# A mixture-of-experts layer on one core: routed rows added to the output by indirect DMA instead of a combining stage

### Which function is being tuned?

```python
x = x + attention(_layernorm(x), ctx_1024, mask)            # per batch, 16 heads of 32
t = _layernorm(x).reshape(-1, 512)                          # 4096 tokens
scores = sigmoid(t @ w_gate.T)                              # 16 experts in 4 groups
group_scores = top_k(scores.reshape(T, 4, 4), 2)[0].sum(-1)
masked = where(expert in the best 2 groups, scores, -inf)
_, idx = top_k(masked, 4)
w = take_along_axis(scores, idx, axis=1)
weights = w / (w.sum(-1, keepdims=True) + 1e-06)
combine = (one_hot(idx, 16) * weights[..., None]).sum(1)    # [4096, 16], four nonzero in a row
g = silu(einsum('th,efh->tef', t, w1_e)); u = einsum('th,efh->tef', t, w3_e)   # F = 256
routed = einsum('tef,ehf,te->th', g * u, w2_e, combine)
shared = (silu(t @ w1_s.T) * (t @ w3_s.T)) @ w2_s.T         # 512 hidden values
x = x + routed + shared
```

### What does the change do?

`stage_combine` is gone. The routing stage runs the shared expert for all 16 batches, so `base` holds residual plus shared expert when it ends. `base` is now the output tensor itself, which gets 512 spare rows behind its 4096. The routing weights (16 per token) are stored beside each row of `xn2`, so a gathered row is 528 values long and brings its weights. In the expert stage VectorE scales each result row by the weight of its expert as it leaves PSUM, and GpSimd adds the 128 rows to the output by an indirect DMA with an add; places of a block that hold no token add to spare rows. An add waits for the one two before it, and at a change of expert also for the one just before it. The loads of the expert weights are issued by SyncE instead of GpSimd, up to seven blocks ahead. The gathered rows have 8 buffers instead of 4, and are loaded five blocks ahead instead of three. The diff, cut to its core:

```diff
+        weight_ready, weight_stored, spill_zeroed, spill_stored = (
+            sem(n) for n in ("weight_ready", "weight_stored", "spill_zeroed", "spill_stored"))
+        weight_rows = T["xn2"][:, :, 512:512 + E].rearrange("b (t p) e -> p (b t) e", p=P)
...
                 shared.transfers(sp, step)
+                if step == 4:
+                    sp.wait_ge(weight_ready, 1)
+                    sp.dma_start(weight_rows, weight[:]).then_inc(weight_stored, 16)
+                    sp.wait_ge(spill_zeroed, 1)
+                    sp.dma_start(T["spill"], spill[:]).then_inc(spill_stored, 16)
             sp.wait_ge(shared.base_stored, 16 * shared.count)
+            sp.wait_ge(weight_stored, 16)
+            sp.wait_ge(spill_stored, 16)
 
...
+            nc.gpsimd.memset(spill[:], 0.0).then_inc(spill_zeroed, 1)
...
+            nc.gpsimd.iota(adds_before[:].rearrange("p (q r) -> p q r", r=4), pattern=[[16, BLOCKS // 4], [0, 4]], base=0,
+                           channel_multiplier=0, allow_small_or_imprecise_dtypes=True).then_inc(made, 1)
...
-            link(v.tensor_tensor(weight[:], weight[:], weight_sum[:].rearrange("p (t o) -> p t o", o=1).to_broadcast([P, NT, E]),
-                                 ALU.mult))
+            v.tensor_tensor(weight[:], weight[:], weight_sum[:].rearrange("p (t o) -> p t o", o=1).to_broadcast([P, NT, E]),
+                            ALU.mult).then_inc(weight_ready, 1)
...
+                v.memset(table_f[:, 4, 0:1], 16.0)
                 link(v.tensor_tensor(table_f[:, 2, 1:BLOCKS], table_f[:, 1, 1:BLOCKS], table_f[:, 1, 0:BLOCKS - 1],
                                      ALU.not_equal))
+                dve.wait_ge(made, ROUTE_CONSTS)
+                link(v.scalar_tensor_tensor(out=table_f[:, 4, 1:BLOCKS], in0=table_f[:, 2, 1:BLOCKS], scalar=16.0,
+                                            in1=adds_before[:, 0:BLOCKS - 1], op0=ALU.mult, op1=ALU.add))
...
                         link(v.scalar_tensor_tensor(out=token_high[:], in0=tokens_ps[:, 0, 0:BLOCKS], scalar=float(P),
                                                     in1=token_of[:], op0=ALU.mult, op1=ALU.add))
-                        link(v.tensor_copy(plan["token"][:], token_high[:]))
+                        link(v.scalar_tensor_tensor(out=spare[:], in0=token_of[:], scalar=0.5, in1=spare_row[:],
+                                                    op0=ALU.is_lt, op1=ALU.mult))
+                        link(v.tensor_scalar(token_high[:], token_high[:], 1.0, None, ALU.subtract))
+                        link(v.tensor_tensor(spare[:], spare[:], token_high[:], ALU.add))
+                        link(v.tensor_scalar(plan["token"][:], token_high[:], 0.0, None, ALU.max))
+                        link(v.tensor_copy(plan["row"][:], spare[:]))
...
+        passed_on = sb("passed_on", [1, BLOCKS])
+        rows = sb("rows", [P, TURNS, D + HEADS])
...
-            def load_weights(b):
-
-                expert = entry(pool, 0, b, HEADS - 1)
-                slot = entry(pool, 1, b, WEIGHT_SLOTS - 1)
-                new = entry(pool, 2, b, 1)
-                free_at = pool.value_load(table[0:1, 3, bass.ds(b, 1)], min_val=1, max_val=BLOCKS)
-                if b >= WEIGHT_SLOTS:
-                    pool.wait_ge(down_ready, free_at)
-                for part, source in enumerate((T["w_high"], T["w_low"])):
-                    src = source[bass.ds(expert, 1), :, :].rearrange("a p w -> (a p) w")
-                    pool.dma_start(weights[:, part, bass.ds(slot * W, W)], src,
-                                   cond=new).then_inc(weights_loaded[b % TURNS], 16)
-
             def load_rows(b):
 
-                at_least(pool, turned, b - 3)
-                pool.indirect_dma_start(rows[:, b % 4, :], None, xn2_rows,
+                at_least(pool, result_ready, b - TURNS + 1)
+                pool.indirect_dma_start(rows[:, b % TURNS, :], None, xn2_rows,
                                         bass.IndirectOffsetOnAxis(ap=plan["token"][:, b:b + 1], axis=0),
-                                        bounds_check=keep["tiles"] * P - 1, oob_is_err=False).then_inc(rows_loaded[b % 4], 16)
-
-            for b in range(3):
+                                        bounds_check=keep["tiles"] * P - 1,
+                                        oob_is_err=False).then_inc(rows_loaded[b % TURNS], 16)
+
+            def add_result(b):
+
+                if 0 < b < 5:
+                    pool.wait_ge(stored[b - 1], 16)
+                elif b:
+                    apart = pool.value_load(table[0:1, 4, bass.ds(b, 1)], min_val=16, max_val=16 * (BLOCKS // 4))
+                    pool.wait_ge(stored[(b - 1) % 4], apart)
+                    nc.gpsimd.tensor_tensor(passed_on[:, b:b + 1], ident[0:1, 0:1], ident[0:1, 1:2], ALU.add)
+                    pool.wait_ge(stored[(b - 2) % 4], 16 * ((b - 2) // 4 + 1))
+                pool.wait_ge(result_ready, b + 1)
+                pool.indirect_dma_start(T["out"], bass.IndirectOffsetOnAxis(ap=plan["row"][:, b:b + 1], axis=0),
+                                        result[:, b % 4, :], None, bounds_check=keep["tiles"] * P + 4 * P - 1, oob_is_err=True,
+                                        compute_op=ALU.add).then_inc(stored[b % 4], 16)
+
+            pool.wait_ge(ident_ready, 1)
+            for b in range(5):
                 load_rows(b)
-            for b in range(WEIGHT_SLOTS):
-                load_weights(b)
             for b in range(BLOCKS):
-                if b + 3 < BLOCKS:
-                    load_rows(b + 3)
-                if b + WEIGHT_SLOTS < BLOCKS:
-                    load_weights(b + WEIGHT_SLOTS)
+                if b + 5 < BLOCKS:
+                    load_rows(b + 5)
+                if b >= 2:
+                    add_result(b - 2)
+            add_result(BLOCKS - 2)
+            add_result(BLOCKS - 1)
+            for turn in range(4):
+                pool.wait_ge(stored[turn], 16 * (BLOCKS // 4))
 
         @block.sync
         def _(sp):
-            def store(b, turn):
-                dst = sorted_y[bass.ds(b, 1)].rearrange("a p d -> (a p) d") if not isinstance(b, int) else sorted_y[b]
-                sp.wait_ge(result_ready, b + 1)
-                sp.dma_start(dst, result[:, turn, :]).then_inc(stored[turn], 16)
-
-            for b in range(4):
-                store(b, b)
-            with sp.Fori(1, BLOCKS // 4) as four:
-                for turn in range(4):
-                    store(4 * four + turn, turn)
-            for turn in range(4):
-                sp.wait_ge(stored[turn], 16 * (BLOCKS // 4))
+            def load_weights(b):
+
+                at_least(sp, up_ready, b - TURNS + 1)
+                expert = entry(sp, 0, b, HEADS - 1)
+                slot = entry(sp, 1, b, WEIGHT_SLOTS - 1)
+                new = entry(sp, 2, b, 1)
+                free_at = sp.value_load(table[0:1, 3, bass.ds(b, 1)], min_val=1, max_val=BLOCKS)
+                if b >= WEIGHT_SLOTS:
+                    sp.wait_ge(down_ready, free_at)
+                for part, source in enumerate((T["w_high"], T["w_low"])):
+                    src = source[bass.ds(expert, 1), :, :].rearrange("a p w -> (a p) w").bitcast(F32)
+                    sp.dma_start(weights[:, part, bass.ds(slot * W, W)].bitcast(F32), src,
+                                 cond=new, max_dma_last_dim=4096).then_inc(weights_loaded[b % TURNS], 16)
+
+            for b in range(BLOCKS):
+                load_weights(b)
...
+            def result_out(b, turn, times_stored):
+
+                expert = entry(dve, 0, b, HEADS - 1)
                 dve.wait_ge(down_ready, b + 1)
-                at_least(dve, stored[turn], 16 * nth)
-                nc.vector.tensor_copy(result[:, turn, :], down_ps[:, turn % 2, :]).then_inc(result_ready, 1)
...
-            def body(b, turn, fours, more=True):
+                at_least(dve, stored[turn % 4], 16 * times_stored)
+                nc.vector.tensor_scalar(result[:, turn % 4, :], down_ps[:, turn % 2, :],
+                                        rows[:, turn, bass.ds(D + expert, 1)], None, ALU.mult).then_inc(result_ready, 1)
...
-def stage_combine(nc, T, keep, plan, shared_w, batches):
...
 def program(nc, T):
     B, S, D = T["x"].shape
     NT = B * S // P
     BLOCKS = NT * TOP_K + HEADS
-    last = 2 * (4 * B // 16)
     T = dict(T)
-    T["xn2"] = nc.dram_tensor("xn2_rows", [B, S, D], F32).ap()
+    T["base"] = T["out"][0:B * S, :].rearrange("(b s) d -> b s d", b=B)
+    T["spill"] = T["out"][B * S:B * S + 4 * P, :].rearrange("(r p) d -> p r d", p=P)
+    T["xn2"] = nc.dram_tensor("xn2_rows", [B, S, D + HEADS], F32).ap()
     T["xn2_t"] = nc.dram_tensor("xn2_columns", [B, P, D // P, S], F32).ap()
     T["w_high"] = nc.dram_tensor("weights_high", T["w_experts"].shape, F32R).ap()
     T["w_low"] = nc.dram_tensor("weights_low", T["w_experts"].shape, F32R).ap()
-    T["base"] = nc.dram_tensor("base_rows", [B, S, D], F32).ap()
```

(114 more changed lines are left out.)

16 lines of the change are left out of this document (6 added, 10 removed).

### What did one profiled run look like?

One profiled execution on the slowest core, in us unless ns is written; L12 is line 12 of the kernel. 1 busy time (PEld: TensorE's weight loads), 2 busy tenths in 40 slices (PEclk: granted clock), 3 DMA queues, 4 the chain that ended last, 5 costly groups with the idle time before them and its releaser, 6 DMA issues. The chain is left out here.

```text
span 1869.0 us, 37873 instructions
## 1 busy us (share of the span) xinstructions
PE 1673.6 (90%) x11396; PEld 1368.8 (73%) x11397; DVE 1136.0 (61%) x1765; ACT 678.0 (36%) x1036; POOL 709.8 (38%) x891
## 2 busy tenths in 40 slices
PE   5888999999999975679859999999999999979891
PEld 5677777777777753669747888888888888868891
DVE  4767777777667764999713444444444444437775
ACT  4556656655666553111112222222222222222110
POOL 1343433443344433089112222222222222217776
PEclk9889999999999986889979999999999999999996
DMA  4455565455445555412135455655555555539987
GB/s 179 172 195 200 207 200 209 175 196 197 173 170 197 180 210 208 156 37 91 57 119 178 172 179 186 224 185 174 174 180 173 175 190 216 189 112 327 322 255 217
DMA packets 104520, 343.81 MB, mean 184 GB/s; under 512 B 12544, under 2 KB 14592, under 8 KB 99072
## 3 DMA queue, kind: packets, MB, share of 16 engines
q1 hardware_dynamic: 77216, 211.87, 31.8%
q0 software_dynamic: 27232, 131.09, 20.9%
HBM read 610.30 MB, written 132.12 MB: 397 GB/s over the span
## 5 line engine op out<-in xcount | busy, mean ns | idle before, releaser
L63 PE MATMUL up_ps<-expert_weights,rows_t 128*128 x1728 | 468.9, 409 | 10.6 <-DMA expert_weights<-weights_low 9.5
L63 PEld LDWEIGHTS up_ps<-expert_weights,rows_t 128*128 128x128 f32 x1728 | 305.3, 190 | 65.4 <-issue 14.8
L709 DVE TENSOR_TENSOR probs<-probs,bound 128x1024 f32<-128x1024 f32 x128 | 186.6, 1498 | 101.1 <-ACT probs L538 101.0
L1345 POOL DMA_INDIRECT rows<-xn_rows,token_of_place x144 | 145.5, 1011 | 223.3 <-PE rows_ps L1381 193.5
L63 PE MATMUL down_ps<-expert_weights,hidden_t 128*128 x864 | 222.6, 393 | 1.0 <-DVE hidden_t L1495 1.0
L63 PEld LDWEIGHTS down_ps<-expert_weights,hidden_t 128*128 128x128 f32 x864 | 158.9, 187 | 41.5 <-issue 1.3
L1576 POOL DMA_INDIRECT picked_rows<-sorted_y,place_of x128 | 146.4, 1143 | 71.8 <-issue 37.8
L295 POOL TENSOR_TENSOR expert_part_low<-expert_part,expert_part_high 128x1536 fp32r<-128x1536 f32 x36 | 140.6, 3904 | 71.6 <-ACT expert_part_high L573 71.6
L1451 ACT CAST rows_t<-rows_ps 128x512 fp32r<-128x512 f32 x144 | 84.5, 587 | 220.5 <-PE rows_ps L1381 220.5
L1491 DVE TENSOR_TENSOR hidden<-up_ps,silu_g 128x256 f32<-128x256 f32 x144 | 61.1, 425 | 155.8 <-ACT silu_g L1461 155.8
L300 POOL TENSOR_TENSOR o_t<-o_all,o_t 128x256 fp32r<-128x256 f32 x64 | 47.2, 737 | 265.6 <-ACT o_t L568 265.6
(11 more groups left out here) (186 smaller groups left out, 2675.3 us busy)
## 6 DMA issues: line engine op xcount, KB each, us to landing
expert_weights<-weights_high POOLq DMA_DIRECT2D x144, 1536.0 KB
expert_weights<-weights_low POOLq DMA_DIRECT2D x144, 1536.0 KB
sorted_y<-result SPq DMA_DIRECT2D x144, 256.0 KB, 2.0
expert_part<-in_w_experts SPq DMA_DIRECT2D x36, 768.0 KB, 6.0
weights_high<-expert_part_high SPq DMA_DIRECT2D x36, 768.0 KB, 3.3
weights_low<-expert_part_low SPq DMA_DIRECT2D x36, 768.0 KB, 4.0
ctx_in<-in_ctx_t SPq DMA_DIRECT2D x16, 512.0 KB, 4.0
x_in<-in_x SPq DMA_DIRECT2D x16, 512.0 KB, 6.0
```

What stands on the lines that cost most here:

```text
L63: instruction = nc.tensor.matmul(out, left, right, start=(first and n == 0 and k == 0), stop=(last and n == len(pairs) - 1 and k == 2))
L709: nc.vector.tensor_tensor(x, x, allowed, ALU.min).then_inc(masked, 1)
L1345: pool.indirect_dma_start(rows[:, b % 4, :], None, xn2_rows, bass.IndirectOffsetOnAxis(ap=plan["token"][:, b:b + 1], axis=0), bounds_check ...
```

### What were the times without the change?

| quantity | value |
|---|---|
| time, median of 3 runs | 1864.42 us |
| profiled execution, its own time | 1870.67 us |
| span of the profiled execution | 1869.0 us |
| TensorE (PE) busy | 1673.6 us, 90% |
| VectorE (DVE) busy | 1136.0 us, 61% |
| ScalarE (ACT) busy | 678.0 us, 36% |
| GpSimd (POOL) busy | 709.8 us, 38% |
| mean granted TensorE clock | 0.939 |
| attention stage, about | 0 to 740 us |
| routing stage, about | 740 to 975 us |
| expert stage, about | 975 to 1675 us |
| combining stage | 1675 to 1869 us |

### What was predicted before the run?

TensorE was taken to pace the expert stage, GpSimd's gathers with VectorE's sums to end combining. Span 1869 - 194 + 136 + 4 + 7 = 1822 us, times some 5 us lower: 1818 us, between 1795 and 1875 us.

### What happened to the run time?

New time over old: 0.9678, so faster.

The changed kernel takes 1803.12 us, the median of four runs (1801.52 to 1810.28), against 1864.45 us before: a ratio of 0.9678, with a 95% interval of 0.9652 to 0.9705. The profiled execution has a span of 1799.8 us.

What follows compares the result with a forecast made beforehand.

Steps and rivals of the forecast that it cites:

- The balance: Whole kernel: the combining stage's 194 us go, 136 us of shared batches, 4 us and 7 us come; faster 0.78.
- a last add at the end: End of the expert stage: only the last add, about 7 us, stands behind the end.
- Little idle time in routing can take the new work: Routing stage: TensorE has no gap in 880 to 905 us, so eight shared batches add about 136 us.
- seams: Routing stage: 4 us added on top of the eight shared batches' about 136 us.
- The rate read from one stretch: Routing, 880 to 905 us: 180 matmuls in 25 us, so one shared batch takes about 17 us.
- this stretch before it, 93% busy: Routing, 830 to 930 us: TensorE still 93% busy, so little idle time can take the new work in.
- The expert stage keeps its pace: Expert stage: TensorE sets about 4.8 us for each of 144 blocks, and the adds do not slow it.
- 6 to 7 us for an add: Expert stage: estimated time of one add, which must also read its target; a gather lands in 3.5 to 4.7 us.
- the slow ending: Expert stage: adds of 11 to 12 us make the pace 5.5 us or more, about 100 us more, 1915 us; slower 0.19.
- one may take over 9 us: Expert stage: with two adds under way, one may take over 9 us before it holds up a 4.8 us block.
- the crowding by weight loads: Expert stage: weight loads crowding the adds, one possible reason given for an add taking 11 to 12 us.
- some 5 us below the span: Whole kernel: timed runs lie some 5 us below the span, so 1822 us of span becomes 1818 us.

### Why was the prediction right, and which terms were off?

**The balance was right: the stage that goes is longer than what comes in its place.** The prediction gave 1818 us, within 1795 to 1875 us, by setting the combining stage that goes against the shared expert's work in routing and a last add at the end. The kernel took 1803 us against 1864 us. In the traces 194.1 us went, routing grew by 118.9 us, and the expert stage with its end by 16.5 us. The main cause of the gain is that the combining stage was bound by gathers which the adds make unnecessary: with the shared expert taken out of it, and nothing else changed, that stage still lasted 190.8 us with TensorE idle, and the kernel took 1978 us. Putting adds in the place of store, gathers and sums, with the weight loads moved to SyncE and more buffers for the gathered rows, brought it from there to 1803 us, 175 us less. The buffers were not tried alone.

**"Little idle time in routing can take the new work" was too cautious by 21 us.** The prediction put 136 us of TensorE work and 4 us for seams there, and routing grew by 118.9 us (121.2 us if the stage ends at the first instruction of the next one). Three things make up the 21 us. Eight batches cost 128.5 us of TensorE's time and not 136 us, 16.1 us each instead of 17. The rate read from one stretch, 180 matmuls in 25 us, gives 16.7 us for the 120 matmuls of a batch, which was rounded up to 17; and that stretch held 40 of the longer down matmuls to 114 up ones, where a batch has 24 to 96. TensorE's idle time in routing fell from 50.9 to 41.1 us (9.8 us, of which 2.3 us are the place of the boundary). And no cost of seams can be seen (4 us). The idle time did not go where the stage looked thin: its last 47.6 us before and its last 45.0 us after have 16.5 and 16.6 us of it. It went from the middle. There VectorE was busy 95.7 of 105 us before, because its work of ranking was cut into 5 parts that ran beside the shared batches, and TensorE sat idle 11.6 us; with the same work cut into 13 parts VectorE is busy 126.8 of 226 us, and TensorE idle 1.8 us. That the spreading is the reason was not tried by itself, but with the shared expert moved and nothing else changed the middle was as full (215.75 of 216 us). The prediction had this stretch before it, 93% busy, and took it for full.

**"The expert stage keeps its pace" nearly held.** The prediction took the blocks to lose nothing and the last add to cost 7 us. Measured: the end behind the last down matmul grew from 4.4 to 12.4 us (+8.0 us), the start before the first up matmul from 12.0 to 15.2 us (+3.2 us), and the 144 blocks from 705.9 to 711.2 us (+5.3 us). With the adds left out the blocks took 705.4 us and the kernel as a whole 16.0 us less, so the slower pace against that run is theirs. Against the kernel before it is a balance: there TensorE had lost 3.9 us within the blocks to late gathers, and in the changed kernel, with gathers five blocks ahead, it lost none. Two traces of one kernel differ in this stretch by up to 2.1 us.

**The adds are hidden by the second one in flight, as the prediction said.** It estimated 6 to 7 us for an add. With one add under way instead of two, it was 5.7 us from the start of an add to the release of the next one; the block took 6.03 us instead of 4.94 us on average and the kernel 1978 us, 175 us more. That is the slow ending that the prediction named, with the same mechanism: adds that take longer than TensorE's block. It had put this at add times of 11 to 12 us for two in flight, and held that one may take over 9 us. Between changes of expert 5.7 us leave a wide margin. At a change there was little of it: in the run with one add under way, 15 of the 143 intervals were 9.3 to 10.5 us long, each at a load of new weights, so the crowding by weight loads that the prediction feared is real, but hits about one block in ten. In the changed kernel the longest add took 10.9 us from issue to landing, and VectorE never waited for a result buffer.

**What the prediction left out: the issue of the expert weights.** It counted GpSimd's 1.0 to 1.16 us per indirect DMA but never asked whether GpSimd's queue had room, and gave the move of the weight loads to SyncE no price. With the loads back on GpSimd the kernel took 1909 us, 106 us more than the changed one and 2.5% slower than the kernel before. An add takes 1.59 us there, a gather 1.05 us, and the register loads, waits and skipped weight loads fill a round to 5.14 us with nobody to wait for, against TensorE's 4.85 us. GpSimd then fell behind, and TensorE waited 82.3 us for weights, at the start and at changes of expert. That run also loads four blocks ahead instead of seven; the kernel before did so too, with no adds, and waited for weights only once. So a part that reads like a detail decides whether the change wins, and that the forecast came out without pricing it was luck: the change already had the loads on SyncE. The Trainium skill, DMA: Bandwidth & Descriptors, section SWDGE vs HWDGE vs iDMA, says that an accumulating DMA can only be issued from GpSimd, while plain transfers belong on SyncE or ScalarE. This case's traces agree with the advice to keep plain loads off GpSimd once adds are on it: 1803 against 1909 us. That SyncE could not issue the adds was not tried.

**The rest is spread between executions, not the change.** The attention stage was 10.5 us shorter in the first trace after, with a granted clock of 0.95 instead of 0.93 over its first 720 us. In a second pair of traces, both at 0.95, it was 4 us longer after than before. Over eight traces it ended between 724.5 and 740.2 us; the latest had a clock of 0.93 and the other seven 0.95, so what makes those seven differ stays open. Of the 15 us between the predicted and the measured time about 12 us are the terms above (21 us less in routing, 9.5 us more in the expert stage). The other 3 us are the balance of two larger ones, and that they nearly cancel is luck. Attention gave 10.5 us. Against it, the prediction took times to lie some 5 us below the span, because it compared the median of the kernel before with the span of a traced execution that was itself 6.2 us long; after, the median lies 3.3 us above the span.

### What carries over to other kernels?

Before judging what a removed stage is worth, ask which engine sets its length; work that merely shared the stage rode nearly free here (194.1 against 190.8 us), and cost 118.9 of its 128.5 us where it was put next, because TensorE was the busy engine there. Scatter-adds beside a TensorE-bound loop were nearly free here (16 us for 144) on two conditions that the runs tested one by one: enough of them in flight to cover their time to landing, and a queue that can do its whole round, register loads and skipped transfers included, within one step of that loop. Size the time to landing at the busiest moment, here the load of new weights, and not at the median. When a queue gets a new duty, add up its round before anything else, and move its plain loads to another queue.

### What did the runs show of the hardware that was not expected?

- An indirect DMA with an add of 128 rows of 2 KB costs GpSimd 1.59 us to issue, where the gather of such rows costs 1.00 to 1.05 us; it lands after 4.8 to 4.9 us (median), the gather after 3.4 us with no adds beside it and 4.3 us with them.
- With one add under way, the time from one add to the next is 5.68 us in the median, and 9.3 to 10.5 us in the 15 intervals beside a load of new expert weights; in one of these the DMA engines were 99% busy over 10 us, at 349 GB/s.
- The adds double the busy share of the DMA engines in the expert stage, from 0.37 to 0.74 in one stretch of 100 us, while what they move rises only from 118 to 171 GB/s; TensorE's blocks still lose less than 1% (705.4 against 711.2 us).
- A conditional load that is skipped is not free for GpSimd: 0.04 us busy, but about 0.3 us of issue before each, besides the register loads. A load that is carried out kept GpSimd busy for about 0.6 us, and SyncE's queue for 0.4 us.
